# GpSimd's split of expert weights is held until VectorE has taken the last maxima

## The chip, the cores and the metric

The kernel runs on one core of a Trainium2 chip. The metric is the time of one execution on the device in microseconds (us); several executions were timed, and one more was taken with the hardware profiler. The engines are named as in the profile: PE (TensorE matmul), PEld (TensorE weight load), DVE (VectorE), ACT (ScalarE), POOL (GpSimd), SP (SyncE, which here issues transfers).

## What is computed

Two layers over 1024 tokens (two batches of 512) of 128 numbers. Each has a part that reads a context of 77 rows (in the second layer cross-attention) and an expert part. The change lies between the attention of the second layer and its experts:

```python
def _L1_xattn_ref(q, k, v, Wq, bq, Wk, bk, Wv, bv, Wo, bo):      # 16 heads of 8
    attn = softmax(einsum('bhqd,bhkd->bhqk', qh, kh) * scale)     # 512 queries, 77 keys
    return (attn @ vh) @ Wo.T + bo
def _L1_ffn_ref(...):                                             # 160 experts, 8 per token
    h1 = silu(einsum('th,eih->eti', x, w_gate))
    return einsum('eti,ehi->th', h1 * combine.T[:, :, None], w_down) + shared
x = x + _L1_xattn_ref(_layernorm(x), ctx_1024, ctx_1024, ...)
x = x + _L1_ffn_ref(_layernorm(x), ...)
```

## The kernel before

Every engine has its instructions written out in an order of its own, and counters (semaphores) tie them together: `then_inc` raises one, `wait_ge` stops the engine's queue until it has been reached. Waits stand in order, so whatever follows a wait on the same engine waits too.

**Attention of the second layer.** Tokens are tiled by 128: 8 tiles (`NT`), 4 per batch. The softmax subtracts a maximum per token and head. TensorE computes scores for a tile (`scores`, line 1403), VectorE takes the negative maxima from PSUM (`take_max`, line 1057, which raises `max_taken` once per reduction), and when a tile is complete it casts the 16 maxima to a high part and subtracts for a low part (lines 1066 and 1067, SBUF to SBUF). TensorE turns these (`turn_max`, line 1410), and they become extra rows of the query operand, so that the second score product (line 1462) comes out shifted. The first batch has 8 reductions, the second 16, so `max_taken` ends at 24. Those of the second batch are woven into the loop over the 32 head-and-batch steps that also holds the shifted scores (line 1462), the exponentials (ACT, line 746), the products with the values (line 1431), transposes (line 1440) and, on VectorE, the normalisation of a group (lines 1076, 1077), the late query rows (line 1102) and the addition of a bias to the residual (line 1104). Then come the output transposes (line 1447), the projection (line 1454), statistics and the router.

**Experts of the second layer.** Their weights come in 20 rounds of 512 KB. SP loads round r into one of two buffers `raw` when the split of round r - 2 is done. GpSimd splits rounds 0 to 4 alone, into a high part (line 507) and a low part (line 510) for each of an up and a down half, four instructions for a round (`split1`); ScalarE shares the later rounds. TensorE multiplies in three terms of high and low parts (lines 1241 to 1243).

**GpSimd's order** around the change: the low parts of the second batch's queries (`queries1_low`, line 567), the splits of rounds 0 and 1, a memset of `parts1`, the splits of rounds 2 and 3, then `rows_low` (line 574, which needs the normalised rows after attention), `gate_rests`, and the remaining rounds.

Of the kernel before, what the change touches and what calls it, by code (L numbers as in the profile page):

```python
# [12 lines left out]
B, T, C = 2, 512, 77  # L13
NT = B * T // P
# [10 lines left out]
GROUPS, HG = 4, 4  # L25
# [47 lines left out]
def build_program(nc, x, ctx, conv_w, conv_b, split_in, consts_in, rows_in, bqk_in, w0_in, sel0_in, w1_in, sel1_in, gate_dram,  # L73
# [6 lines left out]
    with stack:  # L80
# [3 lines left out]
        def sem(name):  # L84
            return stack.enter_context(nc.semaphore(name))
# [172 lines left out]
        max_taken = sem("max_taken")  # L258
# [216 lines left out]
        def _(pool):  # L475
# [48 lines left out]
            def split1(r):  # L524

                pool.wait_ge(l1_loaded[r % 2], 16 * (r // 2 + 1))
                if r == 0:
                    pool.wait_ge(l0_down, UNITS0)
                if r >= NUP:
                    pool.wait_ge(l1_up, 2 * PER1 * (r - NUP + 1))  # L530
                split_part(up_hi[r % NUP], up_lo[r % NUP], raw[r % 2][:, 0:HALF], HALF, l1_up_split, 2 * r)
                if r >= NDOWN:
                    pool.wait_ge(l1_down, PER1 * (r - NDOWN + 1))
                split_part(down_hi[r % NDOWN], down_lo[r % NDOWN], raw[r % 2][:, HALF:2 * HALF], HALF, l1_down_split,
                           2 * r)
# [24 lines left out]
            def queries1_low():  # L560

                mid = slice(HG * D, 2 * HG * D)
                for g in range(GROUPS):
                    pool.wait_ge(q1_hi_ready, g + 1)
                    pool.wait_ge(q1_full_ready, g + 1)
                    dst = q_stack[mid, g, T:2 * T]
                    pool.tensor_tensor(dst, q_full[g][mid, :], dst.bitcast(F32), ALU.subtract).then_inc(q1_lo_ready, 1)
# [44 lines left out]
            bias_low()  # L612
            queries1_low()
            pool.wait_ge(q1_lo_ready, GROUPS)
            for r in range(2):
                split1(r)
            pool.memset(parts1[:, :, :, :], 0.0).then_inc(parts1_zeroed, 1)
# [1066 lines left out]
```

## Time and profile before

| what | value |
|---|---|
| three timed executions | 436.69, 439.19, 439.8 us (median 439.19) |
| the profiled execution | 437.61 us, its span 435.8 us |
| mean granted TensorE clock | 0.937 |
| busy: PE, DVE, ACT, POOL | 395.0, 357.1, 276.1, 130.8 us |

The profile gives busy times by engine, the span in 40 slices of 10.9 us, the chain of work that ended last, and the instructions in order of time. A granted clock of 1.00 is 2.4 GHz, 0.50 is 1.2 GHz.

### The profile page before, as it was taken

The numbers are of one execution on the slowest core, as the hardware profiler recorded it, in microseconds if no ns is written. First come the engines' busy times: TensorE is split into PE (matmuls) and PEld (weight loads), VectorE is DVE, ScalarE is ACT, GpSimd is POOL, SyncE is SP. The second block draws the span as 40 slices with busy tenths as digits, with TensorE's granted clock in tenths as the row PEclk, the third lists the DMA queues.
The fourth block names the chain that finished last, engine by engine and source line by source line (L and its number), as shares of the span: only waits on it lengthen the run. The fifth ranks groups of instructions, "written<-read, shape, count | busy, mean of one in ns | idle before, by whom it ended". The sixth has DMA issues, their size and how long they took to land.

```text
span 435.8 us, 5328 instructions
## 1 busy us (share of the span) xinstructions
PE 395.0 (91%) x1694; PEld 288.8 (66%) x1694; DVE 357.1 (82%) x500; ACT 276.1 (63%) x422; POOL 130.8 (30%) x112
## 2 busy tenths in 40 slices
PE   0688999998587898889999899999999999999995
PEld 0676776776353434666687677777888788878883
DVE  2987977887784745694899999998899889989996
ACT  1462455634367454376877668887888788867762
POOL 3446155551028920034121322332432233210000
PEclk9959999999787559699999999999999999999999
DMA  6301112102000320005977679967996699962821
GB/s 188 132 0 38 37 39 71 38 18 97 0 0 15 93 86 3 0 0 141 215 195 171 146 193 208 220 152 161 220 230 160 142 201 232 191 156 38 189 65 50
DMA packets 25691, 49.34 MB, mean 113 GB/s; under 512 B 2223, under 2 KB 6343, under 8 KB 25663
## 3 DMA queue, kind: packets, MB, share of 16 engines
q1 hardware_dynamic: 24375, 47.46, 46.1%
q10 hardware_dynamic: 1288, 1.53, 1.1%
q8 instruction: 14, 0.23, 0.2%
q14 instruction: 14, 0.11, 0.1%
HBM read 47.97 MB, written 1.02 MB: 112 GB/s over the span
## 4 chain that ended last, share of the span: by engine, by line
PE 65%; DVE 18%; issue 6%; DMA 5%; ACT 3%; SPq 1%; ACTq 1%; DVEq 0%
PE psum L1241 18%; PE psum L1242 17%; PE psum L1243 17%; DMA raw<-w_in 3%; PE psum L1431 3%; PE psum L1462 2%; DVE nmax L1057 2%; DVE values_room L1197 2%; DVE stats L860 1%; DVE xn L872 1%; DVE stacks L1201 1%; DVE hw L1197 1%; SPq L450 1%; PE psum L1440 1%; PE psum L1338 1%
## 5 line engine op out<-in xcount | busy, mean ns | idle before, releaser
L1241 PE MATMUL psum<-xT_hi,w_hi 128*128 128x512 f32 x224 | 94.2, 421 | 3.1 <-ACT k L676 1.4
L1242 PE MATMUL psum<-xT_lo,w_hi 128*128 128x512 f32 x224 | 89.3, 399 | 0.0
L1243 PE MATMUL psum<-xT_hi,w_lo 128*128 128x512 f32 x224 | 89.1, 398 | 0.0
L1201 DVE TENSOR_TENSOR stacks<-hw,stacks 128x1024 fp32r<-128x1024 f32 x40 | 53.1, 1326 | 6.9 <-ACT stacks L804 6.4
L1241 PEld LDWEIGHTS psum<-xT_hi,w_hi 128*128 128x128 f32 x224 | 42.5, 190 | 22.3 <-issue 5.2
L804 ACT ACTIVATE stacks<-hw 128x1024 fp32r<-128x1024 f32 x40 | 42.2, 1056 | 12.5 <-DVE hw L1197 12.5
L1243 PEld LDWEIGHTS psum<-xT_hi,w_lo 128*128 128x128 f32 x224 | 42.7, 190 | 10.2
L1242 PEld LDWEIGHTS psum<-xT_lo,w_hi 128*128 128x128 f32 x224 | 42.7, 191 | 8.1 <-issue 0.2
L543 POOL TENSOR_TENSOR h_all<-raw,h_all 128x512 fp32r<-128x512 f32 x12 | 20.9, 1743 | 68.7 <-ACT h_all L822 68.7
L540 POOL TENSOR_TENSOR w_lo<-raw,w_hi 128x512 fp32r<-128x512 f32 x15 | 25.9, 1727 | 51.4 <-ACT w_hi L813 51.4
L1241 PE MATMUL psum<-stacks,h_all 128*128 128x512 f32 x96 | 38.3, 399 | 2.2 <-DVE stacks L1201 2.2
L1243 PE MATMUL psum<-stacks,h_all 128*128 128x512 f32 x96 | 37.9, 394 | 0.0
L1242 PE MATMUL psum<-stacks,h_all 128*128 128x512 f32 x96 | 37.6, 391 | 0.0
L507 POOL TENSOR_TENSOR w_hi<-raw,const 128x512 fp32r<-128x512 f32 (+1 forms) x21 | 22.4, 1069 | 49.8 <-PE psum L1243 37.7
L798 ACT ACTIVATE silu_more<-psum 128x512 f32<-128x512 f32 x40 | 23.5, 592 | 9.8 <-PE psum L1243 9.7
L1201 DVE TENSOR_TENSOR par_lo<-values_room,par_hi 128x1024 fp32r<-128x1024 f32 x20 | 24.5, 1224 | 2.1 <-ACT par_hi L804 2.1
L1201 DVE TENSOR_TENSOR stacks<-values_room,stacks 128x1024 fp32r<-128x1024 f32 x20 | 24.4, 1221 | 1.9 <-ACT stacks L804 1.9
L510 POOL TENSOR_TENSOR w_lo<-raw,w_hi 128x512 fp32r<-128x512 f32 (+1 forms) x21 | 24.3, 1159 | 1.6
L746 ACT ACTIVATE gate<-psum 77x512 f32<-77x512 f32 x32 | 17.1, 590 | 11.1 <-PE psum L1462 10.8
L804 ACT ACTIVATE par_hi<-values_room 128x1024 fp32r<-128x1024 f32 x20 | 21.2, 1059 | 3.8 <-DVE values_room L1197 3.7
L804 ACT ACTIVATE stacks<-values_room 128x1024 fp32r<-128x1024 f32 x20 | 21.2, 1060 | 3.6 <-DVE values_room L1197 3.6
L1241 PEld LDWEIGHTS psum<-stacks,h_all 128*128 128x128 f32 x96 | 18.0, 188 | 7.3 <-issue 3.0
(263 smaller groups left out, 857.7 us busy)
## 6 DMA issues: line engine op xcount, KB each, us to landing
raw<-w_in SPq DMA_DIRECT2D x20, 512.0 KB, 4.1
turned<-gate_dram SPq DMA_DIRECT2D x20, 512.0 KB, 7.3
more_room<-gate_dram SPq DMA_DIRECT2D x20, 512.0 KB, 8.0
gate<-gate_dram SPq DMA_DIRECT2D x20, 512.0 KB, 9.1
raw<-w_in SPq DMA_DIRECT2D x8, 384.0 KB, 3.1
resid<-x SPq DMA_DIRECT2D x1, 512.0 KB, 4.0
gate_dram<-gate_rows SPq DMA_DIRECT2D x1, 480.0 KB, 3.7
par<-split_in ACTq DMA_DIRECT2D x1, 464.0 KB, 9.0
```

The lines of the kernel that those rows point to most:

```text
L507: pool.tensor_tensor(high, full, const[:, ONES:ONES + 1].broadcast_to([P, width]), ALU.mult)\
L510: pool.tensor_tensor(low, full, high.bitcast(F32), ALU.subtract).then_inc(done, 1)
L540: pool.tensor_tensor(up_lo[r % NUP], raw[r % 2][:, 0:HALF], up_hi[r % NUP].bitcast(F32), ALU.subtract)\
L543: pool.tensor_tensor(down_lo[r % NDOWN], raw[r % 2][:, HALF:2 * HALF], down_hi[r % NDOWN].bitcast(F32), ALU.subtract).then_inc(l1_down_spl ...
L746: act.activation(exps[:, i % NE, :], bank[head_bank(i)][0:C, :], ACT.Exp, scale=SCALE).then_inc(exp_done, 1)
L798: act.activation(silus[w % NSILU][:, i * HALF:(i + 1) * HALF], bank[i], ACT.Silu).then_inc(l1_silu, 1)
L804: act.activation(h1_hi[w % NH1], weighed[w % NHW], ACT.Copy).then_inc(l1_hi, 1)
L1197: dve.tensor_tensor(by_part(weighed[w % NHW]), by_part(silus[w % NSILU]), gates, ALU.mult).then_inc(l1_hw, 1)
L1201: dve.tensor_tensor(h1_lo[w % NH1], weighed[w % NHW], h1_hi[w % NH1].bitcast(F32), ALU.subtract)\
L1241: mm(dst, wh, rh, start=start, stop=False)
L1242: mm(dst, wh, rl, start=False, stop=False)
L1243: return mm(dst, wl, rh, start=False, stop=stop)
```

## The change

One wait is added to GpSimd's order, between the wait for its own query parts and the split of the first two rounds. `NT + NT // B * GROUPS` is 8 + 4 * 4 = 24, the number of all reductions of the maxima. Nothing else is changed.

```diff
             bias_low()
             queries1_low()
             pool.wait_ge(q1_lo_ready, GROUPS)
+            pool.wait_ge(max_taken, NT + NT // B * GROUPS)
             for r in range(2):
                 split1(r)
             pool.memset(parts1[:, :, :, :], 0.0).then_inc(parts1_zeroed, 1)
```

## Rows read from the trace of the kernel before

**Rows 1.** The page's 40 slices: the granted TensorE clock in tenths.

```profile
PEclk9959999999787559699999999999999999999999
```

**Rows 2.** The chain of work that ended last: start us, us, what.

```profile
142.79 0.73 DVE nmax_pad L1066
...
150.90 0.94 DVE nmax_pad L1066
...
156.34 1.88 PE psum L1462 x4
```

**Rows 3.** GpSimd in order of time: start us, us, engine, line, operation, [idle before].

```profile
135.02 1.04 POOL L507 TENSOR_TENSOR w_hi<-raw,const 128x512 fp32r<-128x512 f32 x1
...
142.44 1.04 POOL L507 TENSOR_TENSOR h_all<-raw,const 128x512 fp32r<-128x512 f32 x1
...
145.82 1.04 POOL L507 TENSOR_TENSOR w_hi<-raw,const 128x512 fp32r<-128x512 f32 x1
...
150.76 1.04 POOL L507 TENSOR_TENSOR w_hi<-raw,const 128x512 fp32r<-128x512 f32 x1
...
154.37 1.26 POOL L510 TENSOR_TENSOR h_all<-raw,h_all 128x512 fp32r<-128x512 f32 x1
184.25 2.53 POOL L574 TENSOR_TENSOR xT_lo<-shifted,xT_hi 128x512 fp32r<-128x512 f32 x2 [28.62 <-ACT xT_hi L646]
```

**Rows 4.** VectorE in order of time, 145 to 151 us.

```profile
145.73 0.17 DVE L1066 CAST nmax_pad<-nmax 128x16 fp32r<-128x16 f32 x1
145.94 0.97 DVE L1067 TENSOR_TENSOR nmax_pad<-nmax,nmax_pad 128x16 fp32r<-128x16 f32 x1
...
150.00 0.87 DVE L1057 TENSOR_REDUCE nmax<-psum 128x4 f32<-128x308 f32 x2 [2.33 <-PE psum L1403]
```

**Rows 5.** TensorE in order of time, 143 to 153 us.

```profile
143.23 0.63 PE L1462 MATMUL psum<-stacks 128*77 128x512 f32 x1
144.16 1.01 PE L1403 MATMUL psum<-stacks 96*128 96x308 f32 x2 [0.30 <-DVE nmax L1057]
...
152.10 0.47 PE L1410 MATMUL psum<-const,nmax_pad 128*128 128x128 f32 x1 [0.81 <-DVE nmax_pad L1067]
```

**Rows 6.** A release of GpSimd by VectorE, in order of time.

```profile
30.01 0.20 DVE L974 TENSOR_SCALAR chosen<-rank 128x64 f32<-128x64 f32 x1
...
30.35 0.61 POOL L507 TENSOR_TENSOR w_hi<-raw,const 128x256 fp32r<-128x256 f32 x1 [4.87 <-DVE chosen L974]
```

**Rows 7.** VectorE in order of time, 152 to 162 us.

```profile
152.61 1.92 DVE L1102 CAST stacks<-psum 32x512 fp32r<-32x512 f32 x3
...
156.99 0.70 DVE L1102 CAST stacks<-psum 32x512 fp32r<-32x512 f32 x1
157.72 1.23 DVE L1104 TENSOR_TENSOR resid<-resid,rows 128x1024 f32<-128x1024 f32 x1
161.24 0.26 DVE L1076 RECIPROCAL inv<-psum 128x16 f32<-128x16 f32 x1 [2.30 <-PE psum L1440]
```

**Rows 8.** TensorE in order of time, 158 to 177 us.

```profile
160.78 2.48 PE L1462 MATMUL psum<-stacks 128*77 128x512 f32 x5
163.20 1.06 PE L1431 MATMUL psum<-gate,values_room 77*32 77x512 f32 x8
...
168.34 1.06 PE L1454 MATMUL psum<-par,oT 128*128 128x128 f32 x8
...
176.95 2.07 PE L1454 MATMUL psum<-par,oT 128*128 128x128 f32 x8 [0.69 <-ACT oT L754]
```

**Rows 9.** Stretches: us, busy of each engine (instructions), clock, DMA share, GB/s.

```profile
151.00:163.30 12.30, 11.49 (x41) 4.53 (x44) 6.40 (x13) 7.00 (x14) 4.40 (x4) 0.50 0.29 85
163.30:172.00 8.70, 8.21 (x60) 4.10 (x64) 4.22 (x9) 5.01 (x10) 0.00 (x0) 1.00 0.01 3
```

**Rows 10.** SyncE's issues of transfers in order of time.

```profile
139.93 16.06 SPq L436 DMA_DIRECT2D raw<-w_in  x4
196.80 0.35 SPq L457 DMA_DIRECT2D gate_dram<-gate_rows  x1
```

## The prediction

> **What bounds the kernel now.** I read the page's slices first: the row of the granted clock stands at 7, 5 and 5 tenths in the three slices from 131 to 163 us, so TensorE is slow just where GpSimd splits weights [rows 1, 3]. The second view is the chain of work that ended last, in the stretch between the second layer's queries and the end of its attention: what to look for is how often a VectorE line stands between two TensorE lines. Between 134 and 164 us nearly everything in it is TensorE; the exceptions are the maxima of the second batch, and in them one tiny instruction is out of proportion: the cast of 16 numbers per partition at line 1066 stands with 0.73 and 0.94 us [rows 2]. From 152.1 us until 164 the chain is TensorE alone, as in the four score products at 156.34, at a granted clock of 0.50 until 163.3 [rows 2, 9].
>
> The third view says why the cast is long: VectorE's timeline beside GpSimd's. Alone, cast and subtraction (lines 1066, 1067) take about 0.17 us each (the cast of 145.73 us, [rows 4]). The cast that begins at 142.79 lies inside GpSimd's instruction of 142.44 (1.04 us, to 143.48) and ends at 143.52; the one of 150.90 lies inside that of 150.76 (to 151.80) and ends at 151.84; the subtraction of 145.94 lies inside that of 145.82 (to 146.86) and ends at 146.91 [rows 2 to 4]. So a VectorE instruction that moves from SBUF to SBUF stands still until the running split instruction of GpSimd is over. An instruction that reads PSUM does not: the three copies of 152.61 to 154.5 us, during splits, take 0.64 each, and the fourth, with GpSimd idle, 0.70 [rows 7].
>
> **The change, part by part.** The counter reaches NT + NT // B * GROUPS = 24 when the 24th and last reduction of the maxima ends, at 150.87 us (150.00 + 0.87, [rows 4]). GpSimd now begins at 135.02 [rows 3]. The wait therefore holds it for some 15.9 us and takes it out of the stretch in which the casts run.
>
> *What is removed.* Two of the long waits stand before TensorE. The first: without it the cast of 142.79 would take 0.17 to 0.20, not 0.73, so the next reduction and its successor on TensorE would be 0.53 to 0.55 us earlier. TensorE itself begins its score product (line 1462) at 143.23, and such products follow each other at 0.43 us there, so it is free at 143.66 and begins the next pair at 144.16: it can gain 0.50 at most, and the profile gives it 0.30 of idle time [rows 5]. I take 0.50. The subtraction of 145.94 loses 0.79, but no TensorE idle time stands behind it (the list of TensorE's instructions shows none between 144.16 and 152.10), so I cost it at nothing: the 1.94 us of line 1431 and the transposes before the next score pair cover it; without that cover it would be worth 0.79. The third is the cast of 150.90, behind which TensorE waits 0.81 us for its transpose at 152.10 [rows 5].
>
> *What happens to that third wait* is the disputed step, because GpSimd is now released by the very reduction that precedes this cast. Take the reduction's end as zero. The cast begins at 0.03 (150.87 to 150.90) and, unhindered, ends at 0.20; the subtraction begins 0.04 later, at 0.24 (as 145.73 + 0.17 to 145.94). GpSimd began 0.14 after the VectorE instruction that released it at 30.21 [rows 6]; here two more waits that are already met stand behind the new one, so I put its first split instruction at 0.17. That is before 0.24, and an order of this kind has a row: GpSimd at 145.82, the subtraction 0.12 later, blocked until GpSimd's instruction ended [rows 3, 4]. So the subtraction would end at 0.17 + 1.04 + 0.05 = 1.26, where it now ends at 1.18 (152.05 less 150.87). The third wait stays, and costs 0.08 more. If the subtraction wins by a few hundredths, it ends at 0.42 and TensorE's 0.81 are gained.
>
> Sum at 152 us: 0.50 less 0.08 = 0.42 us earlier (1.3 if the subtraction wins; nothing, were the first gain covered by something that the trace does not show).
>
> *What of it reaches the end.* From 152 to 163.3 TensorE is the chain at half clock, 0.50 in the windows' row, and at 1.00 after it [rows 9]. One execution does not show whether the rise would come earlier with the work. If it does, 0.42 stays. If it stays at 163.3, then the 0.42 us of half-clock work done ahead are worth 0.42 x 1.06 / 1.94 = 0.23 (line 1431 at either clock, [rows 8]); and as the projection (line 1454) takes 1.06 at full and 2.07 at half clock, and begins at 176.95 just where the clock falls, work that comes 0.23 earlier wins about as much again there. So 0.2 to 0.45 at the end, and I keep 0.4. The Trainium skill (TensorE: Matmul & The Clock Gate, Part 1) holds that the activity monitor runs free and isn't reset by the kernel; by it the value at 163.3 would be the 0.23, and no row of one execution can show it.
>
> *What is moved.* The splits of rounds 0 to 3 and the memset between them now take from 135.02 to 155.63 (154.37 + 1.26), 20.6 us [rows 3]. The wait stands ahead of all of them in GpSimd's order, and behind them stand rows_low, gate_rests and the rest. Beginning near 150.6 they end near 171.2. The next thing GpSimd has to do is at 184.25, after 28.62 us of idle time [rows 3]: 13 us of cover are left. Without that cover each us would cost a us, as rows_low feeds the first expert products. SyncE's queue moves too: four loads of 512 KB (rounds 2 to 5) are issued between 139.93 and 156 as splits free their buffers, and shift to about 155 to 172; the next instruction in that queue waits for the gates and is issued at 196.80, and nothing else loads then [rows 10]. Cost nothing. TensorE's first use of the split weights is after rows_low.
>
> *What the moved work meets.* VectorE's instructions between 151 and 171 us nearly all read PSUM (copies, reciprocals, normalisation of a group), and these were seen unhindered [rows 7]. The exception is line 1104, which adds a bias to the residual, both operands in SBUF, 1.23 us at 157.72. It would stand still for up to a split instruction, 1.3, and hold up GpSimd for its own 1.2. VectorE is idle for 2.30 us behind it [rows 7], so the chain pays nothing; 0 to 0.3 if it starts late. The rule that speaks against the change is the same one that speaks for it: the Trainium skill (GPSIMD Engine Reference, Specifications) says that GpSimd shares its SBUF interfaces with VectorE, with contention for VectorE instructions with two SBUF inputs or in a two-port mode. By that alone line 1104 would lose what the casts win, a sum near zero; the idle row behind it decides otherwise.
>
> **The base.** The profiled execution took 437.61 us, 1.8 more than its span of 435.8. The three others have a median of 439.19 and lie between 436.69 and 439.8, so one execution differs from the next by more than this change is worth. The mean of the four is 438.3; the profiled one lies 0.7 below it, the median 0.9 above. I set the change against the mean: 438.3 - 0.4 = 437.9. A difference under about 1%, 4.4 us, can't be told from no change here.
>
> **The rivals.** *The subtraction wins the tie*: GpSimd's release takes over 0.24 us, as when its sequencer needs longer for the three waits. Then 1.3 us are gained, 437.0. For it: only 0.07 us decide. Against: the 0.14 of the only VectorE release with a row. Chance 0.25.
>
> *Slower: the rise of the clock is missed.* It came at 163.3 after a run of five dense score products (line 1462, 160.78 to 163.26), while the run of four at 156.34 had not lifted it [rows 2, 8]. If moving the work breaks what lifts it, the stretch of 163.3 to 172 runs at half clock: between 0.88 us (1.94 for 1.06, one group of line 1431) and 8.2 (all of its busy time once more, [rows 9]). I take 3, as the next dense runs come within that stretch: 438.3 - 0.4 + 3 = 440.9. It decides from the point where the run of five no longer precedes the rise. Against: the work moves earlier, so the run is complete sooner. Chance 0.1.
>
> *Faster: the rise comes one run sooner*, at 158.2, where four such products end (156.34 + 1.88, [rows 2]). The 5.0 us from there to 163.3 would take half: 2.5 gained, 435.4. For it: 0.8 us less TensorE idle time ahead if the tie is also won. Chance 0.07.
>
> *It does nothing that can be seen*: the first 0.50 is also covered, 438.3. Chance 0.08. That GpSimd isn't held at all is excluded by its start at 135 against a release at 150.9.
>
> **Chances.** The forecast 0.5, the others as given. Only the far end of the slow rival, with the spread of the executions, passes 4.4 us upwards (0.04), and only the early rise with a low draw passes it downwards (0.05); the rest is within 1%. The range reaches from the early rise, 435.4, a little widened to 435.2, to the late one, 440.8, which also takes in the spread of the executions shown.
>
> **What would show it.** In the changed profile GpSimd's first split begins within 0.3 us of the last reduction, and the block of splits and memset ends by 173. The casts of the second and third tile of the batch, and the subtraction of the third, have 0.17 to 0.20 us. The last tile's subtraction has about 1.0 us if the tie goes as I say, 0.18 otherwise, and TensorE's idle time before its transpose (line 1410) is 0.8 or gone accordingly. Line 1104 has up to 2.5. The first rows_low begins as soon as its ScalarE copy ends. The prediction is wrong if GpSimd's late block ends after rows_low is due, if line 1104 shows up in the chain, or if the clock's rise moves by more than a run of products.

## The result, and the profile after

The changed kernel takes 432.95 us in the median of six executions (429.29 to 436.55), the kernel before, run beside it, 436.7 (434.34 to 439.8): a ratio of 0.990, with a 95% interval of 0.986 to 0.994. It is faster by 1%, below the range of 435.2 to 440.8. The profiled execution took 431.72 us, 5.9 less than that of before, at a mean granted clock of 0.956 where before had 0.937. Ratios, here and below, leave out executions that are sorted as disturbed; some of these are only ones at a low clock, which is the effect in question, so the experiments give means over all executions as well, and two of them the means alone. Line numbers from the added wait on are higher by one.

The page's row of the clock, in 40 slices. Before, the three slices from 131 to 163 us read 7, 5 and 5 tenths [rows 1]; now the two from 129 to 150 read 8 and 6, and the next is at 9.

```profile
PEclk9958999999978699699999999999999999999999
```

GpSimd in order of time (columns as in [rows 3]). It is idle for 14.17 us and then begins 0.13 us after the last reduction; its block of splits and memset ends at 171.95, and 6.47 us of idle time are left before `rows_low`.

```profile
150.38 1.04 POOL L507 TENSOR_TENSOR w_hi<-raw,const 128x512 fp32r<-128x512 f32 x1 [14.17 <-DVE nmax L1058]
...
155.34 2.05 POOL L507 TENSOR_TENSOR w_hi<-raw,const 128x512 fp32r<-128x512 f32 x1
...
170.69 1.26 POOL L510 TENSOR_TENSOR h_all<-raw,h_all 128x512 fp32r<-128x512 f32 x1
178.43 2.53 POOL L574 TENSOR_TENSOR xT_lo<-shifted,xT_hi 128x512 fp32r<-128x512 f32 x2 [6.47 <-ACT xT_hi L647]
```

VectorE in order of time, to be read against [rows 2, 4, 7]. The second tile's cast takes 0.17 instead of 0.73. In the last tile the cast is free too, and the subtraction behind it takes 0.96: GpSimd, released at 150.25, began at 150.38 and the subtraction at 150.49, so GpSimd won the tie as forecast. The bias addition (now line 1105) kept its 1.23, since it came 0.08 ahead of a split; it was GpSimd that waited (the 2.05 above).

```profile
144.17 0.17 DVE L1067 CAST nmax_pad<-nmax 128x16 fp32r<-128x16 f32 x1
...
149.38 0.86 DVE L1058 TENSOR_REDUCE nmax<-psum 128x4 f32<-128x308 f32 x2 [1.57 <-PE psum L1404]
150.28 0.18 DVE L1067 CAST nmax_pad<-nmax 128x16 fp32r<-128x16 f32 x1
150.49 0.96 DVE L1068 TENSOR_TENSOR nmax_pad<-nmax,nmax_pad 128x16 fp32r<-128x16 f32 x1
...
155.26 1.23 DVE L1105 TENSOR_TENSOR resid<-resid,rows 128x1024 f32<-128x1024 f32 x1
```

TensorE in order of time, against [rows 5, 8]. Between 144.61 and the next score pair there are now 0.43 us, the spacing of these products at half clock: the wait is gone. Then comes what the forecast did not have: the group of line 1432 (1431 before), 1.94 us before, takes 1.06 already at 147.55.

```profile
144.61 0.63 PE L1463 MATMUL psum<-stacks 128*77 128x512 f32 x1
145.04 0.97 PE L1404 MATMUL psum<-stacks 96*128 96x308 f32 x2
...
147.55 1.06 PE L1432 MATMUL psum<-gate,values_room 77*32 77x512 f32 x8
...
151.50 0.33 PE L1411 MATMUL psum<-const,nmax_pad 128*128 128x128 f32 x1 [1.43 <-DVE nmax_pad L1068]
...
172.04 1.16 PE L1455 MATMUL psum<-par,oT 128*128 128x128 f32 x8 [0.69 <-ACT oT L755]
```

The stretches of the same execution (columns as in [rows 9]; the clock is the third number from the end). It runs at the lower level until just past 147 us and at the full one, 2.4 GHz, from there. Before, it was at half clock from 136 to 163.3.

```profile
136.65:147.30 10.65, 10.46 (x32) 5.60 (x32) 6.42 (x19) 6.83 (x13) 0.00 (x0) 0.53 0.01 2
147.30:164.00 16.70, 14.39 (x92) 6.58 (x92) 10.62 (x24) 11.26 (x21) 12.94 (x11) 1.00 0.21 60
```

Where the 5.9 us come from, by the same instruction in both profiles. At the last transpose of the first batch (134.54, before 133.28) this execution is 1.26 behind, ahead of any effect of the change. At the first group of line 1432 after 147 it is 0.82 behind (147.55, before 146.73): 0.44 gained, the shortened cast. At the last transpose of the maxima it is 0.60 ahead (151.50, before 152.10): 1.42 more, although its wait has grown from 0.81 to 1.43. At the projection it is 4.91 ahead (172.04, before 176.95): 4.31 more, in a stretch of matmuls at twice the clock. The projection, before at half clock, gives 0.91, and the rest of the kernel is level: the gates leave at 190.88, before at 196.80. So of 7.2 us gained after 134, some 0.4 are the shorter wait; nearly all the rest lies where the granted clock differs.

### The profile page after: what moved, and what is told of

Read it like the earlier page. It is cut to its first block, busy times and chain, and to the rows that moved or that the text cites. A ratio compares the mean times of both kernels' runs of the same rounds, so it can differ in the third digit from the quotient of the medians.

```text
span 429.9 us, 5329 instructions
## 1 busy us (share of the span) xinstructions
PE 385.9 (90%) x1694; PEld 284.1 (66%) x1694; DVE 356.7 (83%) x500; ACT 276.1 (64%) x422; POOL 131.9 (31%) x112
## 4 chain that ended last, share of the span: by engine, by line
PE 65%; DVE 18%; issue 6%; DMA 5%; ACT 3%; SPq 1%; ACTq 1%; DVEq 0%
PE psum L1242 19%; PE psum L1243 17%; PE psum L1244 17%; DMA raw<-w_in 3%; PE psum L1432 2%; PE psum L1463 2%; DVE values_room L1198 2%; DVE stats L861 1%; DVE nmax L1058 1%; SPq L450 1%; DVE xn L873 1%; DVE stacks L1202 1%; DVE hw L1198 1%; PE psum L1404 1%; PE psum L1339 1%
## 5 line engine op out<-in xcount | busy, mean ns | idle before, releaser
L507 POOL TENSOR_TENSOR w_hi<-raw,const 128x512 fp32r<-128x512 f32 (+1 forms) x21 | 23.4, 1113 | 64.6 <-PE psum L1244 38.9
```

The costliest lines, as they stand in the source:

```text
L507: pool.tensor_tensor(high, full, const[:, ONES:ONES + 1].broadcast_to([P, width]), ALU.mult)\
```

## The experiments

Theory A: the gain is TensorE's clock; taking the stall out of the score products lets it rise some 16 us sooner. Theory B: the gain is the shorter waits, and the early rise is that execution's luck. Each timed execution comes with its mean granted clock, so clocks stand beside times. The kernel before has 75 executions with a known clock in these runs, and a mean of 436.96 us.

**The kernel before once more** (no edit).

> The kernel before, unchanged, once more, for the granted clock of each execution beside its time. Theory A (the gain comes through TensorE's clock, which rises sooner when no VectorE stall breaks the dense run of score products near 142 to 147 us): most executions have a mean clock of 0.935 to 0.945 and 435 to 440 us, and a lower time goes with a higher clock along one line. Theory B (the gain is the shorter waits, and the early rise in the profile of the changed kernel is the luck of that execution): the clocks spread as widely as with the change, 0.940 to 0.963, at equal clock the changed kernel is about 1 us faster.

435.36 us in 12 executions, ratio to its own runs beside it 0.997 (0.993 to 0.9997), so 0.3% is what repeating it does. The clocks gather at two values: of all 75 executions of this kernel, 38 lie at 0.930 to 0.937 with a mean of 438.2 us, 32 at 0.940 to 0.946 with 435.9, three just above, and two at 0.960 and 0.961. The changed kernel, its repeat below included, has 12 of 18 at 0.950 or more; its five at 0.940 to 0.946 average 435.8, the same as the kernel before at that clock. B falls on its first count, the equal spread of clocks. On its second, the 1 us at equal clock, the means differ by 0.1 us, but five executions between 433.8 and 438.1 us can't settle it. In the profile of this run the clock rose at 159.9 us. There the second tile's cast met a split for 0.47 us, and the score pair behind it came 0.68 us after the product ahead of it, 0.25 more than the spacing of 0.43; in the first profile it was 0.50 more [rows 5].

**The changed kernel with the stall put back.**

```diff
                 dve.wait_ge(max_taken, n + 1)
+                if t == NT // B + 1:
+                    dve.tensor_tensor(silu_more[:, 1, 0:368], rows[:, 0:368], rows[:, 0:368], ALU.add)
                 wait(dve, nmaxT_psum, t - 1)
```

> The changed kernel, with one extra VectorE addition of 128x368 numbers (into spare room, about 0.55 us) ahead of the cast of the second batch's second tile: it puts back by itself the stall that GpSimd caused there, while GpSimd stays out of the stretch. Theory A: TensorE waits about 0.5 us again before the score pair near 145 us, the clock rises near 160 us instead of near 147, and the time is back at 436 to 437 us, ratio to before 0.997 to 1.003. Theory B: only those 0.5 us are lost, 433 to 434 us, ratio 0.991 to 0.994, the clock as in the changed kernel.

437.99 us, ratio 1.000 (0.997 to 1.004); mean of all 12 executions 437.6, clocks 0.933 to 0.944, none above. All of the gain is gone for one VectorE instruction of 0.54 us, with GpSimd still out of the way. TensorE in order of time shows the two waits and the group of line 1432 (here 1434) back at 1.94. The first wait makes the score pair come 0.84 us after the product ahead of it, 0.41 more than the spacing. The clock rose only at 165.5 us.

```profile
145.38 0.63 PE L1465 MATMUL psum<-stacks 128*77 128x512 f32 x1
146.22 1.01 PE L1406 MATMUL psum<-stacks 96*128 96x308 f32 x2 [0.20 <-DVE nmax L1058]
...
148.78 1.94 PE L1434 MATMUL psum<-gate,values_room 77*32 77x512 f32 x8
...
154.18 0.48 PE L1413 MATMUL psum<-const,nmax_pad 128*128 128x128 f32 x1 [0.84 <-DVE nmax_pad L1070]
```

**The kernel before with the stall filled.**

```diff
-                mm(bank[head_bank(i)][0:C, :], k_stack[:, b, h, :], q_stack[:, h // HG, b * T:(b + 1) * T],
-                   start=True, stop=True).then_inc(scoresT_ready, 1)
+                for _ in range(2 if i == 8 else 1):
+                    last = mm(...)          # the same operands
+                last.then_inc(scoresT_ready, 1)
```

> The kernel before, GpSimd's splits where they were and the cast as late as it was, with the score product of line 1462 for the ninth head step issued twice into the same bank: it fills with TensorE work (0.43 us) the time in which TensorE waits for the late maxima, and delays nothing. Theory A: the dense run is whole again, the clock rises near 147 us in part of the executions, and the time falls by 1.5 to 3.5 us, ratio 0.992 to 0.997. Theory B: no change, ratio 0.999 to 1.002.

The median is 433.92 us and the mean of all seven executions 435.5, 1.5 below that of the kernel before. Four of them lie at a clock of 0.952 or 0.953 and 431.3 to 433.9 us, three at 0.930 to 0.934 and 437.9 to 441.2. With a useless matmul of 0.43 us where TensorE waited, no wait shortened and GpSimd untouched, over half of the executions reach a clock of 0.950, which the kernel before shows in two of 75. But filling the stall does not suffice in each of them. The profile is of one of the three, and TensorE's order of time shows the run whole (the score pair comes 0.93 us after the first of two products, little more than twice 0.43) and the group of line 1431 still at 1.94; the clock rose only at 166.6 us. The early rise is read from the four clocks alone.

```profile
146.57 1.06 PE L1463 MATMUL psum<-stacks 128*77 128x512 f32 x2
147.50 1.01 PE L1403 MATMUL psum<-stacks 96*128 96x308 f32 x2
...
150.06 1.94 PE L1431 MATMUL psum<-gate,values_room 77*32 77x512 f32 x8
```

**GpSimd released by the last subtraction.**

```diff
-            pool.wait_ge(max_taken, NT + NT // B * GROUPS)
+            pool.wait_ge(nmax_ready, NT)
```

> The wait of the change on nmax_ready at 8 instead of max_taken at 24, so that GpSimd is released by the last tile's subtraction rather than by the last reduction, and can't get ahead of that subtraction. Both theories: the subtraction takes 0.18 us, not 0.96, and TensorE's wait before the last transpose of the maxima shrinks by 0.8 us or more. Theory B: 0.8 us faster than the changed kernel, 432 us, ratio to before 0.988. Theory A: the same 0.8, plus a part of the executions in which the now unbroken run lifts the clock sooner: 430.5 to 432, ratio 0.985 to 0.988.

431.94 us, ratio 0.986 (0.982 to 0.990), all six clocks at 0.950 to 0.952: 1.1 us better than the changed kernel by the means (431.7 of six executions against 432.85 of 18 that spread from 429.3 to 438.1, so hardly clear of the scatter), and steadier. The subtraction takes 0.17. The wait of TensorE that I expected to go by 0.8 falls from 1.43 to 0.66. Here the bias addition meets a split that began first and takes 2.28 instead of 1.23, and the reciprocal behind it has no idle time left: the cover named in the prediction is used up at full clock. VectorE in order of time:

```profile
150.81 0.17 DVE L1068 TENSOR_TENSOR nmax_pad<-nmax,nmax_pad 128x16 fp32r<-128x16 f32 x1
...
154.80 2.28 DVE L1105 TENSOR_TENSOR resid<-resid,rows 128x1024 f32<-128x1024 f32 x1
157.11 0.26 DVE L1077 RECIPROCAL inv<-psum 128x16 f32<-128x16 f32 x1
```

**The same wait at 17 and at 16 reductions** (`NT + 9` and `NT + 8` in place of 24), the second of which ties with the second tile's cast.

> The wait of the change at 17 instead of 24: GpSimd is held only until the first reduction after the second tile's cast, so that cast and the score pair behind it are free, while the third and fourth tile's casts meet GpSimd again. Theory A (the unbroken run of score products from about 141 to 147 us lifts TensorE's clock): about as the changed kernel, 432 to 434 us, with executions at a mean clock of 0.950 or more, which the kernel before never showed in 35. A rival within it (all four tiles' casts matter alike): only a third of the gain, 436, no clock above 0.949.

> The wait at 16: GpSimd is released by the very reduction ahead of the second tile's cast, so its first instruction gets between that cast and the subtraction, and the stall before the score pair near 145 us returns, 0.9 to 1.1 us. Theory A: the clock stays at 0.933 to 0.949 in every execution, 436 to 438 us, ratio 0.997 to 1.003: one reduction's difference to the wait at 17 costs some 3 us. Theory B (shorter waits alone): 0.5 us between the two.

At 17: 433.5 us, ratio 0.994 (0.989 to 0.998), mean of 12 433.75, clocks 0.933 to 0.956, six of them above 0.950; about the changed kernel, as A had it. At 16: 434.72, ratio 0.998 (0.995 to 1.001), mean of 12 434.67, but clocks of 0.942 to 0.953, eight of them above 0.950. That is a miss: A as I held it asked for 0.933 to 0.949 and 3 us between the two, and it was 0.9, which 12 executions each hardly tell from nothing. The stall near 146 us did return, 0.54 us, but the one near 152 had gone (GpSimd now stood elsewhere), and the clock rose at 154.4: in TensorE's order of time the line 1432 group at 154.72 is at full rate. The mean clock does not account for all of its time: the eight executions above 0.950 average 434.5 us, the six at 0.952 and 0.953 of the changed kernel run beside it 432.4. No run here says where these 2 us go.

```profile
146.43 1.01 PE L1404 MATMUL psum<-stacks 96*128 96x308 f32 x2 [0.54 <-DVE nmax L1058]
...
149.00 1.94 PE L1432 MATMUL psum<-gate,values_room 77*32 77x512 f32 x8
...
153.68 0.48 PE L1411 MATMUL psum<-const,nmax_pad 128*128 128x128 f32 x1
...
154.72 1.06 PE L1432 MATMUL psum<-gate,values_room 77*32 77x512 f32 x8
```

**The stall near 145 us alone**: the extra VectorE addition on top of the wait on `nmax_ready`.

> The wait on nmax_ready, so that the last tile's stall is gone, with the extra VectorE addition of 0.55 us ahead of the second tile's cast: only the stall near 145 us is put back. It tells why the wait at 16 came out between the two kernels. If the stalls add up, each breaking one run of products, then the rise that is missed near 147 us comes in the next unbroken run, near 153 to 157 us: 434 to 435.5 us. If the stall near 145 alone decides, as I had it, 436 to 437.

432.91 us, ratio 0.988 (0.984 to 0.993), mean 432.4, clocks 0.947 to 0.964. In the profile the early wait costs 0.40 us, as much as where the stall was put back, and the clock rises at 153.8, where the first case had it; in time both cases had it slower. With the wait at 16 it mends the theory: neither stall alone keeps the clock down to 160 us in most executions, it takes both. With both stalls the means are 437.0 (before) and 437.6 (the stall put back); with the late one alone 432.85 (the changed kernel); with the early one alone 432.4; with neither 431.7. The last three can't be told apart.

**The changed kernel once more.**

> The changed kernel once more, unchanged, beside the others: Theory A expects most executions at clocks of 0.945 to 0.963 and 429 to 434 us, with some at the clock and the time of the kernel before (0.933 to 0.944, 436 to 438 us), as its run is whole but a little shorter than with the wait on nmax_ready. If instead all executions come at 0.950 and more, the tie at the last tile makes no difference to the clock.

432.98 us, ratio 0.993 (0.988 to 0.997); of 12 executions, eight at 0.952 and above, one at 0.948 and three at 0.941 with 435 to 438.1 us. Its profile is one of the fastest (span 427.5): the clock did not fall near 137 us at all, as it had in the first profile, though TensorE's rows ahead of that are those of the first profile, 0.28 us later (the transpose of 134.54 at 134.82). The stretches of this profile:

```profile
132.00:136.00 4.00, 1.98 (x8) 1.04 (x9) 2.63 (x7) 3.27 (x6) 2.38 (x3) 1.00 0.00 0
136.00:148.00 12.00, 11.06 (x52) 5.18 (x52) 7.69 (x22) 9.06 (x17) 0.49 (x1) 1.00 0.00 1
```

**TensorE kept busy ahead of the fall**, on top of the wait on `nmax_ready`, and then alone, on the kernel before.

```diff
+            pe.wait_ge(max_taken, NT - 1)
+            keep_busy(5)     # the same score product into a free bank, never read
             turn_max(NT // B - 1)
+            keep_busy(3)
```

> The wait on nmax_ready, and eight repeated score products (into a free bank, never read) where TensorE waits before and after the last transpose of the first batch's maxima, near 132 and 134 us, just ahead of the fall of the clock at about 136. Theory A: the clock doesn't fall there, the run up to 147 us is at full clock too, and another 2 to 4 us are gained: 428 to 430 us, ratio 0.978 to 0.983, mean clock 0.96 to 0.97. If VectorE or ScalarE limits the run at full clock, 1 us at most, 431.

> The kernel before with the eight repeated score products near 132 and 134 us alone, ahead of the fall of the clock at 136 us; GpSimd's splits and all stalls stay where they were. It prices the clock by itself. If the clock is what the change buys, it doesn't fall at 136, the two stalls remain at about 0.5 and 0.8 us, and the time is 430 to 432 us, ratio 0.985 to 0.989, without any change to GpSimd. If the stalls themselves were the gain, 436 to 437.

With the wait: 428.42 us, ratio 0.983 (0.978 to 0.989), all six clocks at 0.963 to 0.968. The stretches of its profile show TensorE busy for 3.86 of the 4 us ahead of 136, and no fall behind them. (The repeat of the changed kernel had 1.98 there and no fall either, so one profile proves nothing; but clocks of 0.963 and more came in six of six executions here, and in three of 18 of the changed kernel.)

```profile
132.00:136.00 4.00, 3.86 (x17) 1.98 (x15) 2.87 (x7) 3.25 (x6) 2.40 (x3) 1.00 0.02 4
136.00:148.00 12.00, 11.15 (x53) 5.22 (x52) 7.45 (x22) 9.05 (x18) 0.69 (x1) 1.00 0.00 0
```

On the kernel before: 430.72 us in the median and 431.5 in the mean of all six, their clocks 0.948 to 0.971. GpSimd's order and its splits are untouched, and eight useless matmuls are worth 5.4 us by the means, at least as much as the change (4.1), as far as six executions can tell. In its profile, TensorE in order of time, the second tile's stall now costs 1.19 us at full clock, and right behind it the clock is at the lower level from 146.7 to 153.5.

```profile
146.34 1.01 PE L1403 MATMUL psum<-stacks 96*128 96x308 f32 x2 [1.19 <-DVE nmax L1057]
```

**The next fall as well**: three, two, two and four such products between the group transposes, the output transpose, the projection and the rows' transposes, on top of the kernel with both the wait on `nmax_ready` and the products near 132 and 134.

> The wait on nmax_ready with the repeated products near 132 and 134 us, and eleven more repeated products where TensorE waits for VectorE and ScalarE between the end of attention and the rows' transposes (168 to 177 us). If the fall of the clock there is avoided too, the eight transposes take 1.25 us instead of 2.48 and the first six router products 0.8 instead of 1.6: 2 us less, 426 to 427 us, clock 0.98. If a repeat stands in the way of a transpose that has become ready, each costs 0.2 us on the path and the gain is 1 us or less.

426.53 us, ratio 0.976 (0.971 to 0.980), all six clocks at 0.974: the fastest version run. By the means it is 1.7 us ahead of the version without them, hardly clear of the scatter of six executions each (425.1 to 429.2, against 426.3 to 430.6). The clock holds, at 1.00 from 132 to 180 us, but, as TensorE's order of time shows, the eight transposes (line 1254) still take 2.33 us, as they wait for VectorE's rows; the router products (16 of them, 3.96 us before) take 2.34.

```profile
171.82 2.33 PE L1254 MATMUL psum<-const,xn 128*128 128x128 f32 x8
173.99 2.34 PE L1512 MATMUL psum<-par,shifted 128*128 128x160 f32 x16
```

## Why the prediction was wrong

*The waits: right.* That a VectorE instruction from SBUF to SBUF stands still during a split, and one that reads PSUM does not, held in every profile. The second tile's cast gave 0.44 of the forecast 0.50. The tie at the last tile went as worked out: GpSimd 0.13 after the reduction (forecast 0.17), the subtraction ending 1.20 after it (forecast 1.26).

*The moved work: right.* The block ended at 171.95 (forecast 171.2), with 6.5 us of cover instead of 13, because what follows came 5.8 us sooner; nothing waited for it. The transfers cost nothing. The cover of the bias addition was there in this profile, but with GpSimd released by the last subtraction it was used up.

*The step that failed is "what of it reaches the end".* It took TensorE's clock as given, rising at 163.3 or a little sooner with the work, and carried 0.42 us through to 0.2 to 0.45. One of the prediction's own signs of being wrong, a rise that moves by more than a run of products, is what came: from 163.3 to near 147.5 us. The stall that the change removes is one of two that held the clock down. With both in place it rose between 159.9 and 165.5 us in all three profiles (before, its repeat, the stall put back). With the early one gone it rose near 147 (the changed kernel, the wait at 17), with the late one gone near 154 (the wait at 16, the early stall alone); the exception is the profile with the early one filled (166.6). Putting back one VectorE instruction of 0.54 us undoes the whole gain, and filling the stall with a useless product brings it about in four of seven executions. So a wait priced at 0.5 us was worth 4 (436.96 less 432.85).

*The rival for an early rise* had the right direction at a chance of 0.07, but the wrong place and price: it looked for the rise behind the four products of line 1462 at 156.34 [rows 2], 2.5 us of gain, and did not ask what the removed stall itself did to the run of products around it. By the rows of before, TensorE was at half clock with 26.2 us of work between 136 and 163.3, so a rise at 147 would run some 16 us of it at twice the rate, for a gain of up to 8 us (an estimate from these rows). That sum could have been made.

*The base* was off too. I set the change against 438.3, the mean of four executions, which by chance lay high: beside the changed kernel the one before had a median of 436.7, and the mean of all 75 is 436.96. Of the miss of 4.95 us (437.9 less 432.95), 1.6 are the base and 3.35 the gain beyond the forecast 0.4.

*What stays open*: why some executions of the changed kernel keep a low clock (five of 18 at 0.940 to 0.945, with 433.8 to 438.1 us), and why in another it didn't fall near 137. Their instructions are the same; the profiles show the rise and the fall but not what decides them. Nor is it shown how a short stall holds the rise back: with the early one at 0.25 us (the repeat of the kernel before) or filled, the two profiles had no rise near 147 either. That it does so in most executions rests on the clocks of the runs with it and without it.

## What to carry to other kernels

Before a short stall on TensorE is priced by its own length, look at the granted clock around it: where TensorE runs at half rate and is the chain, what a stall does to the next rise can be worth many times its length. Where TensorE waits just ahead of a fall, a few matmuls that nobody reads can be cheaper than shortening the wait. And a moved worker that is released by the last instruction that it would hinder, not by the one before it, can't get in between: the subtraction took 0.17 us instead of 0.96, though the 1.1 us of mean time that went with it are hardly clear of the scatter.

## What the runs showed of the hardware

A VectorE instruction of 0.17 us waits for the whole rest of a GpSimd instruction when it comes second (0.96 in the tie; at most 1.30, in the repeat of the kernel before, where a cast began 0.01 us after a split instruction of 1.27); when the larger one on VectorE comes first by 0.08 us, GpSimd waits instead (2.05 for 1.04). TensorE's mean clock falls into a few values over executions of the same program (0.933 and 0.944 for the kernel before) with 2.3 us between their mean times. The Trainium skill (TensorE: Matmul & The Clock Gate, Part 1) says that the throttled clock is the default and that activity releases it, on a monitor that the kernel's start doesn't reset. The rises near 147 us behind TensorE stretches without a stall agree with the first, though the filled stretch in one profile was followed by none. The two profiles of the changed kernel, one with a fall near 137 us and one without, after the same instructions, would fit the second, though no run here isolates it.
